# One program for cross and self attention: self attention's loads and norm in the last batch's slots

## The chip, the cores and the metric

The kernel runs on one core of a Trainium2 chip. The metric is the device time of one execution in microseconds (us), lower is better. All times below are us unless marked ns. PE is TensorE (matmul), PEld its weight loads, DVE is VectorE, ACT is ScalarE, POOL is GpSimd, SP is the engine whose queue issues the DMAs.

## The reference

One layer of a perceiver, float32 throughout:

```
x = x + cross(ctx_1024, layernorm(x), mask)    # 16 batches, 64 queries, 1601 keys, 16 heads of 16
x = x + self_attn(layernorm(x))                # 64 tokens a batch, causal, ALiBi, 16 heads of 16
x = x + switch_head(layernorm(x))              # 8 heads of 128, 8 experts, top 2 for values and outputs

cross:  q, k, v = dst @ Wq.T, src @ Wk.T, src @ Wv.T
        out = softmax(q k' + rel_bias[bucket] , masked) v @ Wo.T
self_attn:  softmax(q k' / 4 + slope * (j - i), causal) v @ W_proj.T
layernorm:  (x - mean) / sqrt(var + 1e-5)
```

## The kernel before

The 1024 rows of x are kept in SBUF as NT = 8 tiles of 128 rows (`x1`), so a tile holds two batches. Every engine has a program of its own, written out in order, and the engines meet at semaphores.

**Cross attention** goes over 16 batches and, in each, over 13 tiles of keys (`NKT = 13`, tile 12 has 65 keys). A slot `g = 13 * batch + tile` is one such tile. PE makes its scores in two halves (`pe_scores`), ScalarE turns each half into exps (`act_exp`, into `pT`), and PE multiplies the exps of two tiles at a time with the values (`pe_values`, into the accumulator `psO`). The first two tiles of a batch get the relative bias added by VectorE (`dve_near`). In the same slots the projections of the next batch are made; the list `slots[g]` says which. The last batch has none, so its slots are short: PE and ScalarE are busy there, VectorE and GpSimd are not.

What a batch ends with: VectorE copies the accumulator (`dve_copy_out`), PE sums the row denominators (use `D`, L367), VectorE takes the reciprocal (L485) and multiplies (L489). After every second batch PE projects with Wo (use `Y`, L371), VectorE adds the result to `x1` (L493) and takes its statistics (L495). The uses D and Y share four PSUM banks in rotation (`bank(n)`), and each waits until the use four places ahead of it has been read. SP loads the second copy of the keys, `k2`, for two tiles at a time, at the latest slot that still leaves room (`sp_keys`).

**Self attention** is a pipeline over the 8 tiles, in NT + 6 = 14 steps. Step n makes these uses on PE: X (transpose of the normalised rows, L1052), QK (queries and keys, L1059), and, for tiles begun earlier, scores (L1110 and L1116, of tile n - 1), O (weights times values, L1080, tile n - 3), Y (projection, L1087, tile n - 3), V (values, L1065, tile n - 2), T0 and T1 (transposes of the weights, L1072, tile n - 2), X2 and L (rows and router of the next stage). In the text X0 and QK0 are X and QK of tile 0, S0 is its scores. VectorE does the softmax (L999, L1003), the sums (L1010, L1012), and the output with its norm (L1016 to L1022, and the four operations of `norm_of`, L851 to L857). ScalarE copies out of PSUM (L916, L957, L960, L927), does the exp (L967), and the logarithm and exp of the norm (L990, L992). GpSimd multiplies the weights by the inverse sums (L883) and makes the normalised rows (L877 for `x1`, L889 for the stage after).

Before its first step the stage needs the norm of all eight tiles of `x1` (DVE L1025 to L857, ACT L929 to L933), the loads of the weights `a_w`, of the constants `alibi`, `parity` and `ident2` and of the output weights, the ALiBi constant cut into two parts (ACT L935, DVE L1030), and zeroed buffers (POOL L1228, L896).

The two stages are two programs (`nc.Block()`). The second starts on every engine when the first is over on all, and its buffers lie where those of the first lay.

Of the kernel before, what the change touches and what calls it, by code (L numbers as in the profile page):

```python
# [9 lines left out]
F32 = mybir.dt.float32  # L10
# [7 lines left out]
P = 128  # L18
# [6 lines left out]
TK = 1601  # L25
# [65 lines left out]
def cross_attention(nc, d, s, sb, sem):  # L91
# [17 lines left out]
    q2 = sb("q2", [P, 2, HG, 4 * TQ], F32R)
# [5 lines left out]
    pT = sb("pT", [P, PTR, H * TQ], F32)  # L115
    oT = sb("oT", [P, DM], F32)
    oR = sb("oR", [P, DM], F32)
    oN = sb("oN", [P, HG, 2 * TQ], F32)
# [42 lines left out]
    o_copied, o_norm = sem("o_copied"), sem("o_norm")  # L161
# [299 lines left out]
    def dve_use(v, use):  # L461
# [29 lines left out]
        elif kind == "Y":  # L491
            v.wait_ge(work_full, n + 1)
            v.tensor_tensor(x1[:, j // 2, :], bank(n)[:, 0:DM], x1[:, j // 2, :], ALU.add).then_inc(y_out, 1)  # L493
            v.wait_ge(y_out, j // 2 + 1)
            v.bn_stats(s["stats1"][:, j // 2, :], x1[:, j // 2, :])  # L495
# [93 lines left out]
    with nc.Block() as block:  # L589
        @block.sync  # L590
        def _(sp):
            sp.dma_start(m16, d["mask"]).then_inc(ld_mask, 16)
            sp.dma_start(wkv[:, 0, :, :], d["xWkT"].rearrange("(k p) f -> p k f", p=P)).then_inc(ld_w, 16)
            sp.dma_start(wkv[:, 1, :, :], d["xWvT"].rearrange("(k p) f -> p k f", p=P)).then_inc(ld_w, 16)
            sp_chunk(sp, 0)
            sp.dma_start(ident[:, :], d["c_ident"]).then_inc(ld_id, 16)
            sp.dma_start(x1[:, :, :], d["x"].rearrange("(n p) f -> p n f", p=P)).then_inc(ld_x, 16)
            sp.dma_start(onehot, d["c_onehot"]).then_inc(ld_rb, 16)
            for i in range(PARTS):
                sp.dma_start(rbT[BUCKETS * i:BUCKETS * i + BUCKETS, :], d["rbT"]).then_inc(ld_rb, 16)  # L600
            sp.dma_start(rb_far[:, :], d["rbT"][BUCKETS - 1:BUCKETS, :].to_broadcast([PARTS * BUCKETS, H])).then_inc(ld_rb, 16)
            sp_chunk(sp, 1)
            sp.wait_ge(mrow, 1)
            sp.dma_start(m8[:, :], d["mask"][0:1, :].to_broadcast([P, TK])).then_inc(mask_in, 16)
            sp.dma_start(wq, d["xWqD"].rearrange("(k p) g f -> p k g f", p=P)).then_inc(ld_q, 16)
            sp.dma_start(s["head_rows"][:, :], d["c_head_rows4"]).then_inc(ld_rest, 16)
            sp.dma_start(s["den_rows"][:, :], d["c_den_rows"]).then_inc(ld_rest, 16)
            sp.wait_ge(wo_set, 1)
            wo_view = d["xWoT"].rearrange("(g j e) n -> j e g n", j=4, e=DK)
            for j in range(4):  # L610
                sp.dma_start(s["woP"][32 * j:32 * j + DK, :, :], wo_view[j]).then_inc(ld_rest, 16)
            sp_chunk(sp, 2)
# [1178 lines left out]
```

## Time and profile before

| | |
|---|---|
| median of 3 runs | 1358.71 us (1358.13 to 1359.66) |
| the profiled execution's own time | 1362.14 us |
| its span, first to last instruction | 1360.4 us |
| mean granted clock of PE, 1.0 is full | 0.983 |
| busy: PE, PEld | 1296.3 (95%), 1117.0 (82%) |
| busy: DVE, ACT, POOL | 971.6 (71%), 825.9 (61%), 633.7 (47%) |
| the two programs meet at | 833.6 of the span |
| clock in tenths, 40 slices of 34.0 | 9979999999999999999999996999999999999999 |

A timeline row has the start and the length in us, engine, line, operation, output and inputs, and the count of instructions that were merged; in brackets it has how long the engine idled before it and what ended that. A matmul of float32 counts as two records. The slice with clock 6 begins at 816.

### The profile page before, as it was taken

What the parts mean: (1) busy time and instruction counts of PE and PEld (TensorE: products, weight loads), DVE (VectorE), ACT (ScalarE), POOL (GpSimd) and SP (SyncE); (2) the same over time, 40 slices, a digit from 0 to 9 for tenths busy, and PEclk for the clock granted to TensorE, in tenths of its full rate; (3) what the DMA queues carried; (4) which work ended last, traced back from release to release, by engine and by line L of the source; (5) the groups of instructions that cost most, each with busy time, mean ns of one, the idle gap of its engine ahead of it and who ended that gap; (6) DMA issues with size and microseconds to landing.
All of it is one profiled execution on the core that took longest, in us unless ns stands there. A gap on an engine that the chain in (4) does not pass through costs nothing. (4 is left out here: it accounts for less than half of the span.)

```text
span 1360.4 us, 35930 instructions
## 1 busy us (share of the span) xinstructions
PE 1296.3 (95%) x14426; PEld 1117.0 (82%) x14426; DVE 971.6 (71%) x2490; ACT 825.9 (61%) x1545; POOL 633.7 (47%) x502
## 2 busy tenths in 40 slices
PE   6989999999999999999999995889999999999997
PEld 5579888988988888898898884777788888888885
DVE  7476776677677677657667642778888888888887
ACT  4347767767767767777777773666644444444443
POOL 3634424343443444334344201553276777677764
PEclk9979999999999999999999996999999999999999
DMA  5322233233223233322322224100011101110000
GB/s 133 121 52 75 66 83 84 75 84 77 68 76 84 76 79 87 78 66 78 83 75 69 63 51 163 80 2 1 1 63 62 63 1 62 63 62 1 1 1 32
DMA packets 70405, 86.47 MB, mean 64 GB/s; under 512 B 18416, under 2 KB 57056, under 8 KB 68960
## 3 DMA queue, kind: packets, MB, share of 16 engines
q1 hardware_dynamic: 70240, 84.18, 22.3%
q8 instruction: 115, 1.88, 0.6%
q14 instruction: 50, 0.41, 0.1%
HBM read 54.78 MB, written 3.15 MB: 43 GB/s over the span
## 5 line engine op out<-in xcount | busy, mean ns | idle before, releaser
L458 ACT ACTIVATE pT<-ps,mcols 128x512 f32<-128x512 f32 (+1 forms) x416 | 309.2, 775 | 97.1 <-PE ps L391 56.6
L514 POOL TENSOR_TENSOR cL<-ctx,cH 128x512 fp32r<-128x512 f32 (+1 forms) x64 | 122.9, 1921 | 441.3 <-ACT cH L417 359.4
L470 DVE TENSOR_TENSOR kHL<-ps,kHL 64x512 fp32r<-64x512 f32 (+2 forms) x256 | 146.6, 572 | 191.1 <-ACT kHL L430 186.5
L477 DVE CUSTOM_DVE_ANT_0 ps<-ps,mneg 128x512 f32<-128x512 f32 (+1 forms) x384 | 231.8, 650 | 33.7 <-PE ps L354 31.4
L390 PE MATMUL ps<-qh,kHL 128*128 128x256 f32 (+1 forms) x832 | 219.6, 287 | 0.1
L391 PE MATMUL ps<-q,k 128*128 128x256 f32 (+1 forms) x832 | 215.3, 281 | 0.0
L354 PE MATMUL ps<-kHL,qh 128*128 128x512 f32 (+2 forms) x512 | 175.2, 375 | 7.5 <-issue 4.2
L1556 ACT ACTIVATE f_part<-late_ps,f_gate 128x256 f32<-128x256 f32 x256 | 107.4, 471 | 111.4 <-PE late_ps L1682 99.6
L1511 POOL TENSOR_TENSOR f_acc<-f_acc,f_part 128x512 f32<-128x512 f32 x128 | 165.6, 1294 | 14.3 <-ACT f_part L1556 14.2
L1575 DVE SCALAR_TENSOR_TENSOR f_vh<-late_ps,f_gate,f_vh 128x128 f32<-128x128 f32 x448 | 157.2, 351 | 20.8 <-DVE f_vh L1575 0.5
L390 PEld LDWEIGHTS ps<-qh,kHL 128*128 128x128 f32 (+1 forms) x832 | 154.2, 185 | 8.0 <-ACT pT L458 1.6
L430 ACT ACTIVATE kHL<-ps 64x512 fp32r<-64x512 f32 (+2 forms) x256 | 127.5, 498 | 53.4 <-PE ps L341 48.9
L391 PEld LDWEIGHTS ps<-q,k 128*128 128x128 f32 (+1 forms) x832 | 154.0, 185 | 7.0
L1589 DVE SCALAR_TENSOR_TENSOR x<-late_ps,f_gate,x 128x256 f32<-128x256 f32 x256 | 123.4, 482 | 24.3 <-PE late_ps L1682 19.7
L348 PE MATMUL ps<-wH,cH 128*128 128x256 f32 (+1 forms) x416 | 119.2, 286 | 0.0
L348 PE MATMUL ps<-wL,cH 128*128 128x256 f32 (+1 forms) x416 | 118.4, 285 | 0.0
L348 PE MATMUL ps<-wH,cL 128*128 128x256 f32 (+1 forms) x416 | 118.4, 285 | 0.0
L354 PEld LDWEIGHTS ps<-kHL,qh 128*128 128x128 f32 x512 | 92.8, 191 | 29.1 <-DVE mx L477 11.1
L405 PE MATMUL ps<-pT,V 128*17 128x64 f32 x6656 | 114.7, 220 | 0.1
L405 PEld LDWEIGHTS ps<-pT,V 128*17 128x17 f32 x6656 | 95.3, 97 | 21.3 <-issue 15.1
L1649 PE MATMUL late_ps<-f_vH,f_xH 128*128 128x512 f32 x256 | 105.8, 413 | 0.0
L1682 PE MATMUL late_ps<-f_oH,f_cH 128*128 128x512 f32 x256 | 100.5, 393 | 2.5 <-DVE x L1589 2.4
(198 smaller groups left out, 2867.3 us busy)
## 6 DMA issues: line engine op xcount, KB each, us to landing
k<-kHL SPq DMA_DIRECT2D x192, 128.0 KB, 2.4
ctx<-in_ctxT SPq DMA_DIRECT2D x32, 512.0 KB, 4.4
vraw<-in_vw SPq DMA_DIRECT2D x8, 1024.0 KB, 5.1
oraw<-in_ow SPq DMA_DIRECT2D x8, 1024.0 KB, 7.1
ctx<-in_ctxT SPq DMA_DIRECT2D x16, 321.0 KB, 4.1
ctx<-in_ctxT SPq DMA_DIRECT2D x16, 256.0 KB, 4.1
m<-in_mask SPq DMA_DIRECT2D x16, 200.1 KB, 4.1
q_store<-pT SPq DMA_DIRECT2D x2, 1024.0 KB, 5.4
```

The costliest lines, as they stand in the source:

```text
L348: mm = pe.matmul(bank(n)[0:kw, z * DM:z * DM + DM], a[:, r, k, a0:a0 + kw], b[:, 1, k, :], start=(q == 0), stop=(q == len(prods) - 1))
L354: mm = pe.matmul(bank(n)[:, 0:w], qh[:, j % QR, i // 2, (i % 2) * P:(i % 2) * P + P], kHL[par][:, i // 2, k0:k0 + w], start=True, stop=True)
L390: pe.matmul(o, kHL[b % 2][:, h, a:a + kw], qh[:, b % QR, h, :], start=True, stop=False, skip_group_check=True)
L391: mm = pe.matmul(o, k2[:, at, h, col:col + kw], q2[:, b % 2, h, :], start=False, stop=True, skip_group_check=True)
L405: mm = pe.matmul(psO[r:r + DK + 1, x * TQ:x * TQ + TQ], V[b % 2][0:kw, t, h, :], pT[0:kw, g % PTR, h * TQ:h * TQ + TQ], start=(t == 0 and ...
L430: act.activation(kHL[par][rows, 2 * i + g, k0:k0 + w], bank(n)[rows, 0:w], ACT.Copy).then_inc(k_hi, 1)
L458: act.activation(pT[0:kw, g % PTR, c], psS[0:kw, u % 3, :], ACT.Exp, bias=s["mcols"][0:kw, 1, t, b:b + 1], scale=s["mcols"][0:kw, 0, t, b: ...
L470: v.tensor_tensor(kHL[par][other, 2 * i + g, k0:k0 + w], bank(n)[rows, 0:w], kHL[par][rows, 2 * i + g, k0:k0 + w].bitcast(F32), ALU.subtra ...
L477: v.tensor_tensor_reduce(bank(n)[:, 0:w], bank(n)[:, 0:w], bias, 1.0, -3e38, ALU.add, ALU.max, mx[:, par, i, c:c + 1]).then_inc(maxed, 1)
L1511: pool.tensor_tensor(acc[:, t, :, :], acc[:, t, :, :], part[:, x, :, :], ALU.add).then_inc(acc_step, 1)
L1575: v.scalar_tensor_tensor(out=vh[:, r, :], in0=src, scalar=gate_of(h, t, 0, e), in1=vh[:, r, :], op0=ALU.mult, op1=ALU.add).then_inc(v_step, 1)
L1589: v.scalar_tensor_tensor(out=x2[:, t, :], in0=bankU[k % 3][:, e * DM:e * DM + DM], scalar=gate_of(h, t, 1, 2 * k + e), in1=x2[:, t, :], op ...
```

## The change

Cross attention and self attention become one program, so that an engine goes on to the next stage when its own part is over. For that the buffers get one address plan, in which the parts of self attention that are needed early lie over buffers that the last batch uses no more (`kHL0`, `V0`, `ctx`, `cH`, `cL` and smaller ones; the last batch has an odd number). PSUM becomes one tensor, with the accumulator in bank 3 and the shared banks in 4 to 7. `spent` and `over` are the waits that stand for "the buffer is free". ScalarE loads the table set with both exp and logarithm at the start of cross attention (L665 before), in place of the one with exp alone, and no other at the boundary.

```diff
@@ cross attention, SP: loads behind the keys of three slots of the last batch
             if is_slot(g + 2) and batch_tile(g + 2)[1] % 2 == 0:
                 sp_keys(sp, g + 2)
+            if g + 2 in (NKT * (B - 1) + 6, NKT * (B - 1) + 8, NKT * (B - 1) + 10):
+                loads(sp, (g + 2 - NKT * (B - 1) - 6) // 2)
@@ cross attention, ScalarE
-            act.preload_act_table_set("exp_and_others")
+        act.preload_act_table_set("natural_log_exp_and_others")
...
+            if g == NKT * (B - 1) + 6:
+                norms(act)
@@ cross attention, VectorE
+            if g == NKT * (B - 1) + 3:
+                norms(v)
@@ cross attention, PE: without the last D and Y, which last_use makes
-            for g in range(FIRST, LAST + 1):
+        for g in range(FIRST, NKT * B + 1):
+    def last_use(pe, kind):
+        pe_use(pe, (B - 1, 0, kind, 0))
+    def spent(eng):
+        eng.wait_ge(s_full, 2 * (NKT * (B - 1) + 2))
+        eng.wait_ge(near_added, 4 * B)
+    def over(eng):
+        eng.wait_ge(exp_out, 2 * NKT * B)
+        eng.wait_ge(pv_done, NKT * B)
+        eng.wait_ge(y_out, B // 2)
@@ self attention, SP
+    def sp_loads(sp, n):
+        if n == 0:
+            cross["spent"](sp)
+            (a_w, parity, ident2)
+        elif n == 1:
+            (alibi)
+        else:
+            (wproj)
     def sp_program(sp):
-        (a_w, parity, ident2, alibi, wproj)
+        cross["over"](sp)
         (sel, qkw, rank, route, experts of heads 0 and 1)
@@ self attention, GpSimd: after the zeroing, which now waits for spent
-        norm_rows(0)
         pool.wait_ge(small_in, 32)
         pool.tensor_copy(ident2R[:, :], ident2[:, :]).then_inc(ident2_ready, 1)
+        pool.wait_ge(alibi_in, 16)
+        pool.tensor_copy(alibiR[:, :], alibi).then_inc(alibi_hi, 1)
+        pool.wait_ge(alibi_hi, 1)
+        pool.tensor_tensor(alibiR[64:128, :], alibi[64:128, :], alibiR[64:128, :].bitcast(F32), ALU.subtract).then_inc(alibi_lo, 1)
+        pool.wait_ge(alibi_lo, 1)
+        norm_rows(0)
@@ self attention, ScalarE
+    def act_norms(act, part):
+        n = (slice(0, NT - 1), slice(NT - 1, NT))[part]
+        act.wait_ge(n1, (NT, NT + 6)[part])
+        act.activation(rstd1[:, n], ve1[:, n], ACT.Ln).then_inc(n1_log, 1)
+        act.wait_ge(n1_log, 2 * part + 1)
+        act.activation(rstd1[:, n], rstd1[:, n], ACT.Exp, scale=-0.5).then_inc(n1_log, 1)
         for step in range(STEPS):
+            if step == 3:
+                act_norms(act, 1)
@@ self attention, VectorE: dve_norms has the seven tiles of batches 0 to 13, last_variance tile 7
         for step in range(STEPS):
+            if step == 1:
+                last_variance(v)
+            if step == 4:
+                norm_of(v, 4, mv1, ve1[:, NT - 1:NT], rstd1[:, NT - 1:NT], newt[:, NT - 1:NT], n1, NT + 6, n1_log)
@@ self attention, PE
+            elif i:
+                pe.wait_ge(*((cross["row_sums"], B - 1), (cross["row_sums"], B), (cross["rows_out"], B // 2))[i - 1])
...
                 use(kind, n)
+                if step == 0:
+                    cross["last_use"](pe, "D" if kind == "X" else "Y")
```

In the diff, words in brackets stand for the DMAs of these tensors, whose lines are as before. Three places of the new order follow.

PE at the boundary, before. The accumulator's last values (L405) are followed by D, by Y, and after the branch to the second program by X0, QK0, X1 and S0.

```order
L391 MATMUL ps<-q2,k2 65x256
L405 MATMUL ps<-pT,V1 17x64 x48
L367 MATMUL ps<-oT,den_rows 128x256
L371 MATMUL ps<-woP,oN 128x256 x4
L589 UNCONDITIONAL_BRANCH
L1634 UNCONDITIONAL_BRANCH
L1052 MATMUL late_ps<-ident,a_xn 128x128 x2
L1059 MATMUL late_ps<-a_xs,a_w 128x128 x8
L1052 MATMUL late_ps<-ident,a_xn 128x128 x2
L1110 MATMUL late_ps<-a_alibiR,a_ident2R 128x256 x4
```

PE at the boundary, now:

```order
L400 MATMUL ps<-q2,k2 65x256
L414 MATMUL ps<-pT,V1 17x64 x48
L1111 MATMUL ps<-ident,a_xn 128x128 x2
L376 MATMUL ps<-oT,den_rows 128x256
L1118 MATMUL ps<-a_xs,a_w 128x128 x8
L380 MATMUL ps<-woP,oN 128x256 x4
L1111 MATMUL ps<-ident,a_xn 128x128 x2
L1170 MATMUL ps<-a_alibiR,a_ident2R 128x256 x4
L1176 MATMUL ps<-f_pT,a_qs 64x128 x16
```

X0 (L1111) stands ahead of D (L376), and QK0 (L1118) between D and Y (L380).

VectorE from the output of tile 0 to the softmax of tile 3, before. These are the end of step 3 and the start of step 4.

```order
L1010 TENSOR_REDUCE a_rs<-f_pT 128x16
L1012 RECIPROCAL a_rs<-a_rs 128x16
L851 SCALAR_TENSOR_TENSOR a_newt<-a_ve2,a_rstd2 128x1
L853 TENSOR_TENSOR a_newt<-a_newt,a_rstd2 128x1
L855 TENSOR_SCALAR a_newt<-a_newt 128x1
L857 TENSOR_TENSOR a_rstd2<-a_rstd2,a_newt 128x1
L999 TENSOR_REDUCE a_mx<-late_ps 128x16
```

The same place of VectorE now:

```order
L1070 TENSOR_REDUCE a_rs<-f_pT 128x16
L1072 RECIPROCAL a_rs<-a_rs 128x16
L881 SCALAR_TENSOR_TENSOR a_newt<-a_ve2,a_rstd2 128x1
L883 TENSOR_TENSOR a_newt<-a_newt,a_rstd2 128x1
L885 TENSOR_SCALAR a_newt<-a_newt 128x1
L887 TENSOR_TENSOR a_rstd2<-a_rstd2,a_newt 128x1
L881 SCALAR_TENSOR_TENSOR a_newt<-a_ve1,a_rstd1 128x1
L883 TENSOR_TENSOR a_newt<-a_newt,a_rstd1 128x1
L885 TENSOR_SCALAR a_newt<-a_newt 128x1
L887 TENSOR_TENSOR a_rstd1<-a_rstd1,a_newt 128x1
L1059 TENSOR_REDUCE a_mx<-ps 128x16
```

The four operations for the norm of tile 7 (`a_rstd1`) stand between the norm of the output of tile 0 (`a_rstd2`) and the softmax.

SP in the last batch, now. Before, the keys (L564 then) came without a break, and all loads behind them.

```order
L573 DMA k2<-kHL1 64x2x256 x8
L892 DMA a_w<-in_aWT 128x2x768
L893 DMA a_parity<-in_c_parity 128x2
L894 DMA a_ident2<-in_c_ident2 128x128
L573 DMA k2<-kHL1 64x2x256 x2
L896 DMA f_pT<-in_c_alibi 128x1024
L573 DMA k2<-kHL1 64x2x256 x2
L898 DMA f_pT<-in_aPT 128x2x256
L573 DMA k2<-kHL1 64x2x65 x2
L902 DMA sel<-in_selT 128x2x128
```

Three loads of self attention stand between the keys of tiles 6 to 12 of the last batch; the load of `sel` and all after it wait for the last Y's addition.

## Rows read from the trace of the kernel before

**Rows 1.** Timeline of PE (start us, us, engine line op tiles) around the boundary.
```profile
823.14 1.79 PE L405 MATMUL ps<-pT,V 128*17 128x64 f32 x96
...
825.57 0.67 PE L367 MATMUL ps<-oT,den_rows 128*128 128x256 f32 x2 [0.64 <-DVE oT L508]
...
828.64 3.75 PE L371 MATMUL ps<-woP,oN 128*128 128x256 f32 x8 [2.40 <-DVE oN L489]
...
843.12 3.78 PE L1059 MATMUL late_ps<-a_xs,a_w 128*128 128x128 f32 x16 [4.46 <-ACT a_xs L916]
...
848.25 0.71 PE L1110 MATMUL late_ps<-a_alibiR,a_ident2R 128*128 128x256 f32 x4 [0.93 <-ACT f_pT L960]
...
849.51 2.05 PE L1059 MATMUL late_ps<-a_xs,a_w 128*128 128x128 f32 x16
```

**Rows 2.** Timeline of ScalarE at the boundary.
```profile
833.59 1.28 ACT L929 ACT_TABLE_LOAD   x1 [9.13 <-PEq L589]
```

**Rows 3.** DMA issues, 795 to 845: size, median us from issue to landing.
```profile
k<-kHL SPq DMA_DIRECT2D x11, 128.0 KB, 2.4
...
a_w<-in_aWT SPq DMA_DIRECT2D x1, 768.0 KB, 4.6
...
f_pT<-in_c_alibi SPq DMA_DIRECT2D x1, 512.0 KB, 6.7
```

**Rows 4.** Windows: length, busy of each engine, granted clock, DMA.
```profile
824.00:828.00 4.00, 1.54 (x51) 0.82 (x38) 2.15 (x2) 0.46 (x1) 0.00 (x0) 0.87 0.00 0
...
871.40:875.70 4.30, 3.36 (x62) 2.81 (x58) 3.72 (x11) 4.19 (x12) 1.42 (x3) 1.00 0.00 0
...
905.40:908.80 3.40, 1.27 (x39) 0.93 (x37) 2.22 (x3) 2.37 (x8) 2.58 (x2) 1.00 0.00 0
...
908.00:912.00 4.00, 3.41 (x27) 2.98 (x16) 3.79 (x7) 1.58 (x3) 1.86 (x2) 0.61 0.01 4
```

**Rows 5.** Timeline of PE: Y of an earlier batch.
```profile
771.81 1.89 PE L371 MATMUL ps<-woP,oN 128*128 128x256 f32 x8
```

**Rows 6.** Timelines of SP and of ScalarE in the last batch.
```profile
808.70 1.24 SPq L564 DMA_DIRECT2D k<-kHL  x2
...
818.33 2.78 ACT L458 ACTIVATE pT<-ps,mcols 128x512 f32<-128x512 f32 x4 [0.58 <-PE ps L391]
...
821.69 2.77 ACT L458 ACTIVATE pT<-ps,mcols 128x512 f32<-128x512 f32 x4 [0.58 <-PE ps L391]
```

**Rows 7.** Timeline of all engines, steps 3 to 5 of self attention.
```profile
865.98 0.20 ACT L990 ACTIVATE a_rstd<-a_ve 128x1 f32<-128x1 f32 x1
...
867.53 1.23 DVE L999 TENSOR_REDUCE a_mx<-late_ps 128x16 f32<-128x1024 f32 x1
...
867.54 1.22 POOL L889 TENSOR_SCALAR a_xn<-x,a_mv,a_rstd 128x256 f32<-128x256 f32 x1 [4.18 <-DVE a_rstd L857]
...
868.73 1.90 POOL L883 TENSOR_TENSOR f_pT<-f_pT,a_rs 128x1024 f32<-128x1024 f32 x1
...
871.35 1.07 ACT L967 ACTIVATE f_pT<-f_pT 128x1024 f32<-128x1024 f32 x1
...
875.85 0.65 PE L1080 MATMUL late_ps<-f_pT 128*32 128x64 f32 x32 [1.09 <-issue]
```

**Rows 8.** Line L853 (ns min/median/max), then timeline of VectorE and GpSimd.
```profile
L853 DVE TENSOR_TENSOR a_newt<-a_newt,a_rstd x9: 158/159/1824, 835.6 to 918.7; 128x1 f32<-128x1 f32 x8, 128x8 f32<-128x8 f32 x1
...
879.75 1.22 POOL L877 TENSOR_SCALAR a_xn<-x,a_mv,a_rstd 128x256 f32<-128x256 f32 x1
...
880.52 0.15 DVE L1022 TENSOR_SCALAR a_ve<-a_mv 128x1 f32<-128x1 f32 x1
...
906.75 1.90 POOL L883 TENSOR_TENSOR f_pT<-f_pT,a_rs 128x1024 f32<-128x1024 f32 x1
...
906.84 1.82 DVE L853 TENSOR_TENSOR a_newt<-a_newt,a_rstd 128x1 f32<-128x1 f32 x1
```

**Rows 9.** The page's group of the exps (busy, mean ns | idle before).
```profile
L458 ACT ACTIVATE pT<-ps,mcols 128x512 f32<-128x512 f32 (+1 forms) x416 | 309.2, 775 | 97.1 <-PE ps L391 56.6
```

More of the change, by code:

```diff
@@ new lines, in cross_pe @@
+    def cross_pe(pe):
+        for use in lead:
+            if len(use) == 2:
+                pe_ahead(pe, use)
+            else:
+                pe_use(pe, use)
+        pe.wait_ge(q_out, 8)
+        pe.wait_ge(dN_out, 4)
+        for g in range(FIRST, NKT * B + 1):
+            first, half = (len(slots[g]) + 3) // 4, (len(slots[g]) + 1) // 2
+            if is_slot(g):
+                pe_scores(pe, g, 0)
+            for use in slots[g][:first]:
+                pe_use(pe, use)
+            if is_slot(g):
+                pe_scores(pe, g, 1)
+            for use in slots[g][first:half]:
+                pe_use(pe, use)
+            for n in values_in(g):
+                pe_values(pe, n)
+            for use in slots[g][half:]:
+                pe_use(pe, use)
@@ L836, in bank @@
     def bank(use):
-        return s["late_ps"][:, 4 + place[use] % 4, :]
+        return s["late_ps"][:, 4 + (cross["uses"] + place[use]) % 4, :]
     def bank_read(i):
@@ L993, in act_program, with dve_norms, last_variance @@
             beside(step)
+    def dve_norms(v):
+        v.wait_ge(cross["stats_out"], NT - 1)
+        for n in range(NT - 1):
+            v.bn_aggr(mv1[:, n, :], s["stats1"][:, n, :]).then_inc(n1, 1)
+        v.wait_ge(n1, NT - 1)
+        v.tensor_scalar(ve1[:, 0:NT - 1], mv1[:, 0:NT - 1, 1], EPS, None, ALU.add).then_inc(n1, 1)
+        norm_of(v, 2, mv1, ve1[:, 0:NT - 1], rstd1[:, 0:NT - 1], newt[:, 0:NT - 1], n1, NT, n1_log)
+    def last_variance(v):
+        v.wait_ge(cross["stats_out"], NT)
+        v.bn_aggr(mv1[:, NT - 1, :], s["stats1"][:, NT - 1, :]).then_inc(n1, 1)
+        v.wait_ge(n1, NT + 5)
+        v.tensor_scalar(ve1[:, NT - 1:NT], mv1[:, NT - 1:NT, 1], EPS, None, ALU.add).then_inc(n1, 1)
     def dve_program(v, beside):
@@ L1485, in _ @@
         def _(sp):
+            cross["sp"](sp, s["att_loads"])
             heads_sp(sp)
@@ L1501, in _ @@
         def _(pool):
+            cross["pool"](pool)
+            cross["spent"](pool)
             heads_pool(pool)
@@ L1531, in _ @@
         def _(act):
+            cross["act"](act, s["att_act_norms"])
             heads_act(act)
@@ L1635, in _ @@
         def _(pe):
+            cross["pe"](pe)
             turn = heads_pe(pe)
```

404 lines of the change are left out of this document (186 added, 218 removed).

## The prediction

> **What bounds the kernel now.** I read the page first, then the timeline of every engine around the boundary between cross and self attention, then the same for steps 3 to 5 of self attention, then the windows for TensorE's clock. TensorE (PE) is the bound on both sides of the boundary, and the boundary is one long hole in it. The last values of the last batch end at 823.14 + 1.79 = 824.93. The row sums follow (825.57), then the projection Y (828.64), and only at 849.51 does the second QK of self attention start, from where the steps run in a pipeline [rows 1]. Between them stands a chain through other engines: reciprocal, normalisation, Y, a table load of ScalarE (1.28) [rows 2], the norm, its rows on GpSimd, and the constants that are loaded only after the old block is over. The first QK alone took 3.78 [rows 1]. The ALiBi constant lands 6.7 after its issue [rows 3]. PE's clock is at half (1.2 GHz) in most of it: the mean is 0.87 over 824 to 828, with the fall near 827, after 0.67 of work in the 2 us since 824.93 [rows 1, 4]. Y took 3.75 there, while the same eight records took 1.89 at full clock (2.4 GHz) in an earlier batch [rows 1, 5].
>
> **Part 1: loads, zeroing, ALiBi split and seven of the eight norms move into the last batch.** On SP the projection weights (768 KB) and two small loads stand behind the keys of tiles 6 and 7, ALiBi behind those of tiles 8 and 9, issued at 808.70 + 1.24 [rows 6]. With its old delay of 6.7, which it had behind those 768 KB, ALiBi lands at 816.6 at the latest [rows 3]. GpSimd then needs the cast, the subtraction and the first rows: with 1.90 as bound for each of the first two (its operation of 1024 columns at 868.73) and 1.22 for the rows it is done at 821.6, 3.3 before PE asks for them [rows 1, 7]. Cost on the path: 0. The keys of tiles 8 and 9 now stand behind 768 KB. The period of two tiles is 821.69 - 818.33 = 3.36, so the pair of keys ahead is out by about 806.6, and the weights, 4.6 after it, are in at 811.2. The keys are issued at 808.7 and land 2.4 later, at worst 2 more. The exps of tiles 9 and 10 start at 818.33, so those of tile 8 near 816.3 and its scores at 815 or later [rows 3, 6]. Cost 0, bound 2. The two small operations of the norm enter ScalarE's queue after tile 6, where it idles 0.58 for PE in each period of two tiles [rows 6]. Each takes 0.20 (865.98) [rows 7]. So they fit: 0, bound 0.4.
>
> **Part 2: first queries and keys between the last uses.** PE's new order is X0, row sums, QK0, Y, X1, S0, QK1. X0 fits in the 0.64 in which PE waited for the copy of the output, and QK0 (2.05 at full clock, as at 849.51) fits in the 2.40 in which it waited for the normalisation [rows 1]. Nothing on the chain to 828.64 changes: copy, row sums, reciprocal, multiplication. Y starts at 828.64 and takes 1.89, so it ends at 830.5 [rows 5]. X1's two transposes overlap Y's tail (0; bound 0.4). S0 then takes 848.25 to 849.51 = 1.26 until QK1, its queries and keys being long copied. QK1 starts at 831.8 instead of 849.51: **-17.7** [rows 1]. VectorE has to do Y's addition, statistics and the last variance before S0's softmax. They are short and run beside X1 and S0, so 0. From QK1 on the chain QK, copies, scores is the old one.
>
> **Part 3: the eighth norm inside the steps.** (a) ScalarE gets its two small operations in step 3 ahead of the copies of the turned weights, for which O waits on PE. ScalarE is the chain there: +**0.4** [rows 7]. (b) VectorE gets four operations of 128x1 in step 4 ahead of the softmax (867.53). They are short, 0.16 in the median of L853, but they start when GpSimd has just begun a row of its own: 867.54 for 1.22, then 868.73 for 1.90 [rows 7, 8]. The trace has such a meeting: the same operation L853 took 1.82 instead of 0.16 at 906.84, until GpSimd's operation of 906.75 was over [rows 8]. So the first of the four slips in (at 867.5, where the softmax stood), the second waits until 868.8, the third is a TENSOR_SCALAR of 128x1, which the row at 880.52 shows at 0.15 under a busy GpSimd (879.75 to 880.97) [rows 8], and the fourth waits until 870.63. The softmax starts at 870.7 instead of 867.53; its result is ready 2.5 later, at 873.2, and ScalarE's exp, which started at 871.35, waits: **+1.8**. ScalarE is busy 4.19 of the 4.30 from there on to the next turned copies [rows 4], so nothing wins it back. The bounds are 0 (all four run free: 867.53 + 0.65 + 2.5 = 870.7 is in time for 871.35) and 3.1 (the third is held too, the fourth until the end of GpSimd's next 1.22, at 871.9).
> The row at 880.52 is the one against which I weighed a rule. The Trainium skill ("SBUF — State Buffer", section "Who interferes with whom") has VectorE and GpSimd share a port pair as an exclusive lock, which a tensor_tensor with two SBUF inputs needs against a GpSimd read, and which a tensor_scalar can need too. By the rule read so, the third operation is held and the sum is 1.3 worse; by the row it is not, and I take the row.
>
> **Part 4: the clock.** In part 3 PE's wait before the O at 875.85 grows from 1.1 to 2.9 [rows 7]. From 905.4 to 908.8 PE is busy 1.27 of 3.4, and the granted clock over 908 to 912 is 0.61 [rows 4]. That is 4 x 0.39 / 0.5 = 3.1 at half, which costs at most 1.6 of work, and part of such a fall would lie in the wait itself. I take **+0.8**, the middle of 0 and 1.6.
>
> **Sum**: -17.7 + 0.4 + 1.8 + 0.8 = -14.7. The profiled execution's own time is 1362.1 (span 1360.4), so its like becomes 1347.4 with a span of 1345.7. Its 3.4 above the median of 1358.7 is in both, so for the median: 1358.7 - 14.7 = **1344.0**. The rest of the change (addresses in SBUF, other PSUM banks for the same uses, one block instead of two, one table load less at 833.59, which is on the chain already counted) I put at 0, hidden or without a row that prices it.
>
> **Rivals.**
> - *The port costs nothing* (20%). The four operations slip through, or GpSimd starts its row later. -17.7 + 0.4 = -17.3: 1341.4. For it: the lock needs the meeting within 0.1 us, and part 3(a) shifts things. Against it: (a) shifts both engines alike.
> - *The third operation is held too* (8%): +1.3 on the sum, 1345.3.
> - *The clock falls at the boundary all the same* (17%). It fell there before. Now X0 and QK0 fill the holes before Y (idle 0.64 + 2.40 then, some 0.8 left now), which speaks against it. For it: the values of the last batch are narrow matmuls (128*17). QK0 and Y would take 3.8 each while it lasts, as in their old rows, and a fall as long as that of 908 to 912 costs at most 1.6: 1345.6 [rows 1, 4].
> - *Something in the last batch is late* (3%): keys behind the weights, or X0, which now stands at the head of PE's queue, so that the row sums queue behind it. Each us beyond the slack of 3.3 costs one: 2 to 5 make 1346 to 1349.
> - *Slower than before* (2%). The exps of cross attention now run from the table set that has the logarithm too. There are 416 of 0.775, and ScalarE idles 97.1 before them, 0.233 each [rows 9]. If an exp cost more by 0.27 (cover 0.233, plus 14.7/416 = 0.035), the gain is gone, and from there each further 0.01 costs 4.2 us: at 0.30, 1372. Against it: the exp of 1024 columns at 871.35 runs in that set already and takes 1.07, less than twice 0.775 [rows 7].
>
> **How the numbers follow.** The likeliest case has 50% (port 1.8, clock 0 to 1.6: 1343.2 to 1344.8). The range from 1340.5 to 1347.5 takes in the case without the port (less 0.9 for the dip at 908 to 912, which may fall otherwise) and the falls of the clock added to the likeliest; outside lie late loads and the slower case, and part of a double fall. A change of over 0.2% (2.7 us) is what a measurement of this kernel can tell. All cases but the last are faster by more than that: faster 0.97, same 0.01, slower 0.02.
>
> **What would show it.** The profile after should have: PE busy at full clock through 825 to 835, with Y in about 1.9; QK1 at about 832; no table load at the boundary; GpSimd's first rows done before 822; in step 4 the second norm operation at 1 us or more and the fourth near 1.6, and exp late by 1.8; a wait of about 3 us before that step's O. Wrong would be: X0 that waits for its rows, keys that come after 815, scores of the last batch more than 3.4 apart per pair of tiles, or four norm operations of 0.16 each.

## The result, and the profile after

| | before | after |
|---|---|---|
| median | 1358.88 us (4 executions) | 1340.01 us (1339.23 to 1341.19, 4 executions) |
| the profiled execution, its span | 1362.14, 1360.4 | 1341.19, 1339.4 |
| mean granted clock | 0.983 | 0.990 |

The ratio is 0.9854, 95% interval 0.9842 to 0.9866: the kernel is 1.5% faster, some 19 to 20 us. The profiled execution of before is 3.3 above its median and that of after 1.2, so the spans differ by 21.0 and the medians by 18.9. The forecast was 1344.0 with a range down to 1340.5; the measured time is 0.5 below the range. On two other chips the two kernels gave the ratios 0.9854 (0.9837 to 0.9871) and 0.9849 (0.9834 to 0.9865).

PE at the boundary, in the timeline of the kernel after; it answers to [rows 1].

```profile
820.26 1.80 PE L414 MATMUL ps<-pT,V 128*17 128x64 f32 x96
821.99 0.44 PE L1111 MATMUL ps<-ident,a_xn 128*128 128x128 f32 x2
822.91 0.59 PE L376 MATMUL ps<-oT,den_rows 128*128 128x256 f32 x2 [0.49 <-DVE oT L517]
823.34 1.95 PE L1118 MATMUL ps<-a_xs,a_w 128*128 128x128 f32 x16
825.91 1.97 PE L380 MATMUL ps<-woP,oN 128*128 128x256 f32 x8 [0.62 <-DVE oN L498]
...
827.85 0.72 PE L1170 MATMUL ps<-a_alibiR,a_ident2R 128*128 128x256 f32 x4
...
829.12 2.05 PE L1118 MATMUL ps<-a_xs,a_w 128*128 128x128 f32 x16
```

The windows of the same stretch (busy time of PE, PEld, DVE, ACT, POOL, granted clock, DMA) answer to [rows 4].

```profile
820.00:824.00 4.00, 3.44 (x109) 2.87 (x108) 0.88 (x2) 1.97 (x4) 1.85 (x2) 1.00 0.00 0
824.00:828.00 4.00, 3.38 (x23) 2.97 (x22) 1.82 (x3) 1.11 (x3) 0.00 (x0) 1.00 0.02 4
```

Look for X0 in the first hole, QK0 in the second, Y at 1.97, and a granted clock of 1.00 all through. From the end of the last values to QK1 it took 849.51 - 824.93 = 24.58 before and takes 829.12 - 822.06 = 7.06 now. In seven more profiles with the old order at the boundary (all of them runs below) it takes 23.55 to 24.96, in seven more with the new order 6.92. So the gain of this stretch is 16.5 to 18.0.

GpSimd in the last batch (timeline), and two loads (DMA issues).

```profile
814.58 1.04 POOL L937 CAST a_alibiR<-f_pT 128x1024 fp32r<-128x1024 f32 x1 [2.81 <-DMA f_pT<-in_c_alibi]
815.70 2.38 POOL L939 TENSOR_TENSOR a_alibiR<-f_pT,a_alibiR 64x1024 fp32r<-64x1024 f32 x1
818.20 2.43 POOL L914 TENSOR_SCALAR a_xn<-x,a_mv,a_rstd 128x256 f32<-128x256 f32 x2
```

```profile
a_w<-in_aWT SPq DMA_DIRECT2D x1, 768.0 KB, 7.5
f_pT<-in_c_alibi SPq DMA_DIRECT2D x1, 512.0 KB, 6.9
```

The first rows are ready at 818.20 + 1.22 = 819.42, 2.6 before PE wants them. The loads land later behind each other than before [rows 3]. GpSimd waits for them (2.81 ahead of its CAST), PE does not.

Step 4 of self attention, VectorE and GpSimd, which answers to the third and fourth row of [rows 7].

```profile
847.42 0.15 DVE L881 SCALAR_TENSOR_TENSOR a_newt<-a_ve,a_rstd 128x1 f32<-128x1 f32 x1
...
847.61 1.22 POOL L926 TENSOR_SCALAR a_xn<-x,a_mv,a_rstd 128x256 f32<-128x256 f32 x1 [4.65 <-DVE a_rstd L887]
847.61 0.18 DVE L883 TENSOR_TENSOR a_newt<-a_newt,a_rstd 128x1 f32<-128x1 f32 x1
847.82 0.15 DVE L885 TENSOR_SCALAR a_newt<-a_newt 128x1 f32<-128x1 f32 x1
848.01 0.16 DVE L887 TENSOR_TENSOR a_rstd<-a_rstd,a_newt 128x1 f32<-128x1 f32 x1
848.09 1.22 DVE L1059 TENSOR_REDUCE a_mx<-ps 128x16 f32<-128x1024 f32 x1
...
848.79 1.90 POOL L920 TENSOR_TENSOR f_pT<-f_pT,a_rs 128x1024 f32<-128x1024 f32 x1
...
851.42 1.06 ACT L1012 ACTIVATE f_pT<-f_pT 128x1024 f32<-128x1024 f32 x1
```

The first of the four small operations ends before GpSimd's TENSOR_SCALAR begins, the second starts with it, and the third and the fourth lie inside. All take 0.15 to 0.18, and so they do in the eight other profiles that have them in this place. The O of this step waits no longer than before (its row has 1.09 in the brackets, as in [rows 7]):

```profile
855.91 0.65 PE L1139 MATMUL ps<-f_pT 128*32 128x64 f32 x32 [1.09 <-issue]
```

VectorE's addition of the first Y of self attention, before and then after; the table below uses it as a mark.

```profile
864.05 0.43 DVE L1016 TENSOR_TENSOR x<-late_ps,x 128x256 f32<-128x256 f32 x1 [1.41 <-PE late_ps L1087]
```

```profile
844.11 0.42 DVE L1076 TENSOR_TENSOR x<-ps,x 128x256 f32<-128x256 f32 x1 [1.88 <-PE ps L1146]
```

Where the 21.0 between the two spans lie, stretch by stretch:

| stretch | before | after | difference | forecast |
|---|---|---|---|---|
| to the end of the last values | 824.93 | 822.06 | -2.87 | 0 |
| from there to QK1 | 24.58 | 7.06 | -17.52 | -17.7 |
| QK1 to the addition of the first Y of self attention (864.05, now 844.11) | 14.54 | 14.99 | +0.45 | +0.4 |
| from there to the O of the forecast's part 4 (875.85, now 855.91) | 11.80 | 11.80 | 0 | +1.8 + 0.8 |
| from there to the end | 484.55 | 483.49 | -1.06 | 0 |

0.5 of the first line lies ahead of the first batch's end, where profiles of one and the same kernel differ by more than that. The last line can't be told from none: from the last addition of Y to the end of the span it took 444.6 in two profiles of the kernel before and 447.0 in one of a kernel with the same instructions there (banks_only, below).

### The profile page after: what moved, and what is told of

It reads as the page before. It is cut to its first block, busy times and chain, and to the rows that moved or that the text cites. A ratio compares the mean times of both kernels' runs of the same rounds, so it can differ in the third digit from the quotient of the medians.

```text
span 1339.4 us, 35932 instructions
## 1 busy us (share of the span) xinstructions
PE 1289.3 (96%) x14426; PEld 1111.1 (83%) x14426; DVE 969.0 (72%) x2494; ACT 823.8 (62%) x1545; POOL 637.1 (48%) x504
## 4 chain that ended last, share of the span: by engine, by line
PE 79%; DVE 13%; issue 4%; ACT 3%; POOL 1%; DVEq 0%; ACTq 0%; POOLq 0%
PE ps L1752 12%; PE ps L1719 12%; PE ps L350 11%; PE ps L357 8%; PE ps L414 8%; PE ps L363 7%; PE ps L399 6%; PE ps L400 6%; DVE kHL L479 3%; DVE ps L486 1%; PE ps L370 1%; ACT kHL L439 1%; PE ps L1731 1%; PE ps L380 1%; DVE ps L511 1%
## 5 line engine op out<-in xcount | busy, mean ns | idle before, releaser
L1624 ACT ACTIVATE f_part<-ps,f_gate 128x256 f32<-128x256 f32 x256 | 107.4, 471 | 111.7 <-PE ps L1752 99.9
L1644 DVE SCALAR_TENSOR_TENSOR f_vh<-ps,f_gate,f_vh 128x128 f32<-128x128 f32 x448 | 157.3, 351 | 20.5
L1658 DVE SCALAR_TENSOR_TENSOR x<-ps,f_gate,x 128x256 f32<-128x256 f32 x256 | 123.4, 482 | 25.0 <-PE ps L1752 20.1
L363 PEld LDWEIGHTS ps<-kHL,qh 128*128 128x128 f32 x512 | 92.0, 189 | 29.7 <-DVE mx L486 11.5
L1719 PE MATMUL ps<-f_vH,f_xH 128*128 128x512 f32 x256 | 105.7, 413 | 0.0
L1752 PE MATMUL ps<-f_oH,f_cH 128*128 128x512 f32 x256 | 100.9, 394 | 2.1 <-DVE x L1658 1.9
```

What stands on the lines that cost most here:

```text
L363: mm = pe.matmul(bank(n)[:, 0:w], qh[:, j % QR, i // 2, (i % 2) * P:(i % 2) * P + P], kHL[par][:, i // 2, k0:k0 + w], start=True, stop=True)
L1644: v.scalar_tensor_tensor(out=vh[:, r, :], in0=src, scalar=gate_of(h, t, 0, e), in1=vh[:, r, :], op0=ALU.mult, op1=ALU.add).then_inc(v_step, 1)
L1719: mm = pe.matmul(psV[:, 2 * r + x, :], a[:, k, t * P:t * P + P], b[par][:, k, 512 * x:512 * x + 512], start=(q == 0), stop=(q == 5))
L1752: mm = pe.matmul(bankU[k % 3], a[:, t % 2, :], b[par][:, 512 * k:512 * k + 512], start=(q == 0), stop=(q == 2))
```

## The experiments

### What the rest of the change is worth: addresses and banks

The forecast put the new addresses and banks at nothing, and the kernel after gained in every batch of cross attention. One kernel makes the new bank order alone, one the new SBUF order of all buffers alone, both in two blocks with the old order of instructions; with them ran both kernels unchanged.

```diff
@@ banks_only
-    psS, psW, psO = ps[:, 0:3, :], ps[:, 3:7, :], ps[:, 7, :]
+    psS, psO, psW = ps[:, 0:3, :], ps[:, 3, :], ps[:, 4:8, :]
@@ addresses_only: SBUF in the order of after
+    kHL1, k2, qh, q2, pT, oT, oR, oN, identr, head_rows, wH, wL, dT, dN, ctx, V0, cH, cL, kHL0, ...
```

> The kernel before, once more, for a second profile of it. In the first one cross attention took 0.19 us more per batch than in the kernel after (-0.52 at the first batch's end, -3.02 at the fifteenth's). Theory chance: the first profile of before was a slow execution (1362.1 against a median of 1358.9), and this one reaches the same batch 1 to 3 us earlier. Theory layout (addresses or banks): this one is as the first, 0.19 per batch slower than after, whatever its own time.

> The kernel before with the accumulator in PSUM bank 3 and the shared banks 4 to 7 in cross attention, nothing else. Theory banks: the cross part gains 0.19 us per batch, some 2.5 in all, ratio 0.998. Theories addresses and chance: ratio 1.000 within 0.0007.

> The kernel before with the new order of buffers in SBUF, in two blocks as before and with the old banks. Theory addresses: ratio 0.998, 0.19 us less per batch. Theories banks and chance: 1.000 within 0.0007.

> The kernel after, for a narrower interval and a second profile. Ratio 0.986. In step 4 the four operations of the last norm at 0.15 to 0.18 each again if GpSimd's TENSOR_SCALAR never holds VectorE off; a wait of 1 us or more in one of them if the first profile was luck.

Measured: the kernel before 1360.83 (23 executions); banks_only 1359.66, ratio 0.9997 (0.9986 to 1.0008); addresses_only 1357.66, ratio 0.9977 (0.9968 to 0.9987), so 3.1 less; the kernel after 1340.58, ratio 0.9854 (0.9837 to 0.9871). The banks do nothing that shows, the addresses give 1.8 to 4.4.

The trace says where. VectorE's copy of the accumulator marks each batch. Its row for the stretch 440 to 580 (ns min/median/max, start of the first and of the last of three copies) gives the time of two batches: 571.0 - 474.9 = 96.1 before, 568.6 - 472.9 = 95.7 after, 567.8 - 472.2 = 95.6 in addresses_only.

```profile
L508 DVE COPY oT<-ps x3: 414/414/414, 474.9 to 571.0; 128x256 f32<-128x256 f32 x3
```

```profile
L517 DVE COPY oT<-ps x3: 415/415/415, 472.9 to 568.6; 128x256 f32<-128x256 f32 x3
```

```profile
L517 DVE COPY oT<-ps x3: 414/414/415, 472.2 to 567.8; 128x256 f32<-128x256 f32 x3
```

From the 3rd to the 15th copy a batch takes 47.44 to 47.47 in the four profiles with the old addresses and the old or new banks, one padded kernel among them, and 47.22 to 47.28 in all eleven with the new order of buffers: 0.2 a batch, no overlap. And the operation that got faster is the value projection, 1248 matmuls. Here is one of its three parts before, then after (ns min/median/max):

```profile
L348 PE MATMUL ps<-wL,cH x416: 277/282/416, 17.4 to 794.1; 128*128 128x256 f32 x128, 128*65 128x256 f32 x11
```

```profile
L357 PE MATMUL ps<-wL,cH x416: 276/277/415, 17.4 to 791.1; 128*128 128x256 f32 x128, 128*65 128x256 f32 x11
```

These matmuls overlap (they last 0.28 and start 0.12 apart), so a duration alone doesn't say what it costs. Counted in PE's timeline from the start of one matmul to the start of the next, the value projection takes 9.132 of a batch before and 8.895 after (3rd to 15th copy): 0.24 less, and all other matmuls together 0.06 more. That is the gain of the batch. The matmuls of the scores did not change (medians of 281 in both).

### Is it the 64 byte line, or which buffers?

wH, wL, cH and cL began 32 bytes past a multiple of 64 before and on a multiple after. Three kernels shift buffers by one or more unused ones of 32 bytes.

```diff
@@ before_one_pad (base: before) and after_weights_off (base: after, there named pad1): ahead of wH
+    sb("pad0", [P, 8], F32)
@@ after_all_aligned (base: after): one ahead of k2, one ahead of wH, one ahead of qs
```

> The kernel before with one unused buffer of 32 bytes a partition ahead of the weights of cross attention: wH, wL, cH, cL, k2, qh, q2 and V move from 32 bytes past a multiple of 64 to a multiple of 64, pT and kHL1 the other way; nothing else changes. Theory of the 64 byte line: the matmuls of the value projection (their median was 282 ns before and 277 to 279 with the new addresses, 1248 of them) fall to 278, which is worth 1248 x 0.0035 = 4.4, and as qh and q2 are now on the line too, the two matmuls of the scores (medians 281, 1664 of them) could fall by up to 3 ns: 1354 or less, at best 1350. Theory of the distance between buffers (or of the other new places): a shift of all by 32 bytes changes nothing, 1358.7, medians 282.

> The kernel after with one unused buffer of 32 bytes ahead of wH: wH, wL, ctx, cH, cL and kHL0 lie 32 bytes past a multiple of 64, as they did before; the places are otherwise those of after. Theory of the 64 byte line: the matmuls of the value projection are back at a median of 282 ns, the time is 3 to 4.4 above that of after: 1343 to 1344.5. Rival (where the buffers lie, not the line): medians 278 and 1340.

> The kernel after with three unused buffers of 32 bytes, so that all large buffers of cross attention (k2, qh, q2, pT, oT, oN too) lie on a multiple of 64. Theory of the 64 byte line for every moving operand: the score matmuls with qh and q2 (1664, medians 281) fall by 3 ns, 5 less: 1335. If the line matters only for the value projection (its stationary operand starts inside a row of 512 columns), nothing more comes: 1340.

Measured: before_one_pad 1360.09 against 1360.40, ratio 0.9997 (0.9988 to 1.0007), medians 282, 47.45 a batch: nothing. after_weights_off 1340.97, medians 280 to 281, 47.28 a batch, of which the value projection takes 8.93 from start to start. after_all_aligned 1339.40, medians 278 to 279, 47.24 a batch, where its theory had 1335. So a shift by 32 bytes brought the medians most of the way back to 282 and the batches not at all: the median is a poor measure here, the time from start to start a good one. The line is not what made the batches shorter; it may be worth 0.03 a batch, which these runs don't tell from none.

Then two swaps of buffers of equal size in the kernel before, alone and together.

```diff
@@ swap_w: byte at which the buffers begin in a partition
-    wH, wL: 26656    q2: 187744
+    wH, wL: 187744   q2: 26656
@@ swap_c
-    cH, cL: 89376    pT: 208384
+    cH, cL: 208384   pT: 89376
@@ swap_both: both
```

> The kernel before, in which the weights wH and wL of the value projection and the buffer q2 (both 8192 bytes a partition) have changed places: the weights lie at 187744 instead of 26656. One look, read by the trace: the period of two batches (47.2 + 48.9 = 96.1 in every run with the old places, 95.7 in every run with the new) and the median of the value projection's matmuls (282 old, 277 to 279 new). Theory that the place of the moving operand decides: 278 and 95.7. Rival, the place of cH and cL decides: 282 and 96.1.

> The kernel before, in which cH and cL and the buffer pT (both 16384 bytes a partition) have changed places: cH lies at 208384 instead of 89376, pT at 89376. Theory that the place of the stationary operand decides: 278 and 95.7 for two batches. Rival (the weights decide): 282 and 96.1.

> The kernel before with both swaps of places (wH and wL with q2, cH and cL with pT). The period of two batches was 96.11 with the old places, 95.87 with the weights moved, 95.98 with cH and cL moved, 95.69 with the new places of after. If the two effects add, it is 95.74. If it is the distance between the operands that counts, it can be anywhere, above 96 too.

Measured, one profile each, from the 3rd to the 15th copy of the accumulator:

| | a batch | value projection, from start to start | its medians, ns |
|---|---|---|---|
| old places (before) | 47.44 | 9.13 | 282 to 283 |
| swap_w | 47.35 | 9.03 | 279 |
| swap_c | 47.40 | 9.02 | 280 |
| swap_both | 47.50 | 9.17 | 281 |
| new places (after) | 47.26 | 8.90 | 277 to 278 |

Each swap alone gains part, both together nothing. Neither theory came out, nor does the sum of the two effects. So these two pairs of buffers have no good place of their own; what counts is a combination of places. Which one stays open. The single times (1363.41, 1357.58, 1362.87) tell nothing at this size.

### The order on PE, with the loads still early

```diff
@@ order_undone (base: after), PE's step 0
+            if step == 0:
+                cross["last_use"](pe, "D")
+                cross["last_use"](pe, "Y")
...
-                if step == 0:
-                    cross["last_use"](pe, "D" if kind == "X" else "Y")
```

> The kernel after with the last D and the last Y ahead of X0 and QK0 on PE, as before the change; the early loads and norms stay. Theory: Y keeps its place (825.91 to 827.88), then X0 at 827.9, its copy, QK0 at 828.7 to 830.8, its copies until 832.0, S0, and QK1 at 833.3 instead of 829.12: +4.2, so 1344.5. Rival (the clock): PE has 0.6 of work in the 3 us before Y and falls to half as it did before the change; then QK0 and Y take 3.8 each and it is +7 to +8. Rival (the order is worth nothing once the loads are early): 1340.3.

Measured: 1346.92 (1346.13 to 1347.96), ratio 0.9893 (0.9876 to 0.9909) where after has 0.9854: by the ratios 5.3 slower than after, by the medians 6.3 to 7.0 (after had 1339.97 to 1340.58 in its three measurements). PE's timeline, then a window:

```profile
816.87 1.80 PE L414 MATMUL ps<-pT,V 128*17 128x64 f32 x96
...
822.59 3.78 PE L380 MATMUL ps<-woP,oN 128*128 128x256 f32 x8 [2.61 <-DVE oN L498]
826.17 0.64 PE L1111 MATMUL ps<-ident,a_xn 128*128 128x128 f32 x2
827.38 3.75 PE L1118 MATMUL ps<-a_xs,a_w 128*128 128x128 f32 x16 [0.58 <-issue]
...
833.75 2.05 PE L1118 MATMUL ps<-a_xs,a_w 128*128 128x128 f32 x16
```

```profile
824.00:828.00 4.00, 3.42 (x11) 2.46 (x10) 1.19 (x4) 0.38 (x1) 1.02 (x1) 0.50 0.00 1
```

QK1 comes 833.75 - 818.67 = 15.08 behind the last values instead of 7.06, so 8.0 later, and from QK1 to the addition of the first Y of self attention another 0.95 is lost. The whole shows less. In this profile the first batch ends at 135.8, 3.0 earlier than in that of after; the end of the first batch moves between 135.8 and 139.3 over all profiles, and the runs don't say why. The clock falls to 1.2 GHz, and Y, QK0 and X0 take (3.78 - 1.97) + (3.75 - 1.95) + (0.64 - 0.44) = 3.8 more; the other 4.2, by subtraction, is work that stands in line again, as the theory had it. The rival of the clock holds on top of it. X0 and QK0 in the holes did two things, and the second, that PE kept full clock, is about as large as the first.

### The early loads

```diff
@@ loads_behind_the_exps (base: after), SP
-                if g + 2 in (...): loads(sp, ...)
+        sp.wait_ge(exp_out, 2 * NKT * B)       # all exps of cross attention
+        for n in range(3):
+            sp_loads(sp, n)
```

> The kernel after with the loads of the weights, of ALiBi and of the small constants issued when the last exp of cross attention is over (about 820.6) instead of in three slots of the last batch. Theory: ALiBi lands at about 830, GpSimd needs 4.7 for its parts and the first rows, so X0 starts at 834.8 instead of 821.99, and as the row sums, QK0 and Y queue behind it on PE, everything is 12.8 late: 1353, and with a clock that falls in the long wait up to 1357. Rival: what was early was not needed so early (slack of more than 2.6), and it is +10 or less.

Measured: 1353.14 (1352.29 to 1353.57), ratio 0.9940 (0.9925 to 0.9955), by the ratios 11.7 above after and by the medians 12.6 to 13.2, as the first theory has it. PE, and the window ahead of it:

```profile
818.81 1.06 PE L414 MATMUL ps<-pT,V 128*17 128x64 f32 x44
831.36 0.69 PE L1115 MATMUL ps<-ident,a_xn 128*128 128x128 f32 x2 [11.49 <-POOL a_xn L918]
831.84 1.06 PE L376 MATMUL ps<-oT,den_rows 128*128 128x256 f32 x2
832.70 3.60 PE L1122 MATMUL ps<-a_xs,a_w 128*128 128x128 f32 x16
```

```profile
828.00:832.00 4.00, 0.64 (x3) 0.64 (x4) 0.00 (x0) 0.00 (x0) 3.89 (x3) 0.50 0.00 0
```

Against the last values, GpSimd's first rows are ready 14.1 later than in after (830.08 + 1.22 - 819.87 = 11.43 behind their end, in after 2.64 ahead of it) and X0 starts 11.5 later: late rows are paid one for one beyond the slack of 2.6. The row sums queue behind X0 as the forecast's rival feared, and QK1 comes 839.27 - 819.87 = 19.4 behind the last values, 12.3 later than in after. The last 0.8 of that goes with the clock, which is at half (QK0 takes 3.60 instead of 1.95). The theory's 12.8 was partly luck: against the last values, ALiBi came 1.3 sooner than it had it (GpSimd's CAST, which waits for it, starts at 826.5), and the clock made up for 0.8. With the new order on PE, then, late loads take back 12.3 of the 17.5. Together with the 8.0 of order_undone that is more than 17.5, so the two halves of the change overlap and can't be added.

### What VectorE waits for beside GpSimd

```diff
@@ sixteen_fillers (base: after), VectorE
             if step == 4:
+                for i in range(16):
+                    v.tensor_tensor(spare[:, i:i + 1], ve1[:, 0:1], rstd1[:, 0:1], ALU.mult)
                 norm_of(v, 4, mv1, ...)
```

> The kernel after with 16 extra tensor_tensor operations of 128x1 on VectorE in step 4, ahead of the four of the norm of tile 7, so that the later ones meet GpSimd's TENSOR_TENSOR of 1024 columns (848.79 to 850.69 in after) and not only its TENSOR_SCALAR (847.61 to 848.83). Theory (only GpSimd's operation with two tensors holds VectorE's): those under the TENSOR_SCALAR take 0.16 each, the first that starts after 848.8 takes up to 1.9 and ends with GpSimd's, the softmax begins at 850.8 to 852 instead of 848.09, and the time is 2 to 3 above after's: 1342 to 1343.5. Rival (VectorE's small operations are never held in this place): all take 0.16, the softmax begins at 849.6 to 850.9, and the time is 0.5 to 1.5 above after's.

Measured: 1342.80 (1342.02 to 1343.54), 2.8 above after on the same chip (1339.97). VectorE and GpSimd:

```profile
845.64 1.44 DVE L1090 TENSOR_TENSOR a_spare<-a_ve,a_rstd 128x1 f32<-128x1 f32 x16
847.01 0.15 DVE L882 SCALAR_TENSOR_TENSOR a_newt<-a_ve,a_rstd 128x1 f32<-128x1 f32 x1
847.19 1.75 DVE L884 TENSOR_TENSOR a_newt<-a_newt,a_rstd 128x1 f32<-128x1 f32 x1
848.98 0.15 DVE L886 TENSOR_SCALAR a_newt<-a_newt 128x1 f32<-128x1 f32 x1
849.16 0.30 DVE L888 TENSOR_TENSOR a_rstd<-a_rstd,a_newt 128x1 f32<-128x1 f32 x1
849.39 1.21 DVE L1060 TENSOR_REDUCE a_mx<-ps 128x16 f32<-128x1024 f32 x1
```

```profile
845.83 1.22 POOL L927 TENSOR_SCALAR a_xn<-x,a_mv,a_rstd 128x256 f32<-128x256 f32 x1 [4.64 <-DVE a_rstd L888]
847.01 1.91 POOL L921 TENSOR_TENSOR f_pT<-f_pT,a_rs 128x1024 f32<-128x1024 f32 x1
```

The sixteen overlap and take 1.44 in all, 0.15 each in the median, thirteen of them under GpSimd's TENSOR_SCALAR; one, which starts 0.19 behind the start of that, takes 0.37. The first TENSOR_TENSOR that starts inside GpSimd's TENSOR_TENSOR takes 1.75 and ends at 848.94, when that ends (848.92). The last one, 0.25 behind the start of GpSimd's next TENSOR_SCALAR, takes 0.30. So the theory holds for the two operations that the experiment sets side by side, but for a short hold near the start of GpSimd's, and exp starts 2.1 later against the last values (851.90 - 818.62 = 33.28, in after 851.42 - 820.26 = 31.16).

The theory's word "only" does not hold. In two other profiles VectorE's norm of seven tiles happens to meet GpSimd's work on ALiBi: a CAST, which has one input, held a TENSOR_TENSOR of VectorE to its end (0.94 instead of 0.17, in best), and a TENSOR_TENSOR of GpSimd held a TENSOR_SCALAR of VectorE, which has one input itself (2.23 instead of 0.17, in after_all_aligned).

```profile
810.48 1.04 POOL L940 CAST a_alibiR<-f_pT 128x1024 fp32r<-128x1024 f32 x1 [2.96 <-DMA f_pT<-in_c_alibi]
810.60 0.94 DVE L890 TENSOR_TENSOR a_rstd<-a_rstd,a_newt 128x7 f32<-128x7 f32 x1
```

```profile
811.55 2.37 POOL L942 TENSOR_TENSOR a_alibiR<-f_pT,a_alibiR 64x1024 fp32r<-64x1024 f32 x1
811.72 2.23 DVE L888 TENSOR_SCALAR a_newt<-a_newt 128x7 f32<-128x7 f32 x1
```

So the count of GpSimd's inputs does not decide. What makes its TENSOR_SCALAR the one that lets VectorE through stays open.

### The eighth norm off the chain, and the best version

```diff
@@ norm_in_step_2 (base: after), ScalarE
-            if step == 3:                      # ahead of weights_turned
-                act_norms(act, 1)
...
                 copy(("X", n), ...)
+            if step == 2:
+                act_norms(act, 1)
@@ best: this and the three pads of after_all_aligned
```

> The kernel after with the two ScalarE operations of the eighth norm moved from step 3, where they stand ahead of the copies of the turned weights, to step 2 behind the copy of X, where ScalarE then waits 2.34 for QK. Theory: they were on the chain (0.46 of it), so 0.45 less: 1339.6, and in the trace the addition of Y of tile 0 comes 0.45 sooner against the last values. Rival: another wait ends there last, and nothing changes.

> The kernel after with the eighth norm's two ScalarE operations in step 2 and all large buffers of cross attention on a multiple of 64 bytes. Both alone gave 1339.4 and 1339.6 (4 executions each), after 1340.0 and 1340.6. The first is shown in the trace (0.47 less on the chain), the second only in the times: together 1338.9 if it is real, 1339.8 if only the norm counts. Faster than after by 0.5 to 1.3.

> The kernel after unchanged, on the same chip as the others of this call: 1340.3, with a period of 95.67 for two batches, and with the two norm operations 0.47 on the chain.

Measured: norm_in_step_2 1339.63, ratio 0.9846 (0.9832 to 0.9861); best 1340.12 (1338.77 to 1342.25), ratio 0.9853 (0.9835 to 0.9871); after beside best 1339.97 (1339.41 to 1341.98), 0.9849 (0.9834 to 0.9865). PE's last values and VectorE's addition of the first Y, in norm_in_step_2 and then in control_after_2:

```profile
818.74 1.80 PE L414 MATMUL ps<-pT,V 128*17 128x64 f32 x96
...
841.99 0.42 DVE L1076 TENSOR_TENSOR x<-ps,x 128x256 f32<-128x256 f32 x1 [1.42 <-PE ps L1146]
```

```profile
818.85 1.79 PE L414 MATMUL ps<-pT,V 128*17 128x64 f32 x96
...
842.56 0.42 DVE L1076 TENSOR_TENSOR x<-ps,x 128x256 f32<-128x256 f32 x1 [1.88 <-PE ps L1146]
```

841.99 - 818.74 = 23.25 against 842.56 - 818.85 = 23.71: the 0.46 are off the chain, in the trace. As a time they can't be told from none with executions that spread over 1.5 to 3.5. best was expected 0.5 to 1.3 below after and came out level with it, and no version here is shown to beat the changed kernel.

## Why the prediction came out wrong

By its own steps:

- **Part 1, loads and seven norms, cost 0:** right in the cost. The first rows were ready 2.6 ahead of the end of the last values, where 3.3 was to be the least: the bound was too tight, as GpSimd's subtraction took 2.38 and not at most 1.90. The slack covered it. The norm's two operations took 0.22 and 0.21 in ScalarE's idle time.
- **Part 2, -17.7:** right in mechanism and size, -17.5 in this pair of profiles, 16.5 to 18.0 over all. order_undone and loads_behind_the_exps each take back a part of it. The forecast named the clock as a rival and gave the reason against it (the holes are filled); order_undone shows that the clock does fall when they aren't. It priced that rival too low: 1.6, from a fall elsewhere, where QK0 and Y at 3.8 each in its own rows make 3.6, and order_undone has 3.8.
- **Part 3a, +0.4:** right, +0.45, and norm_in_step_2 takes it away again.
- **Part 3b, +1.8: the step that failed.** It took the one meeting that it had found, 1.82 at 906.84 beside GpSimd's TENSOR_TENSOR of 906.75 [rows 8], as the price beside GpSimd's TENSOR_SCALAR of 867.54 [rows 7]. So the second operation was priced by a row with another operation of GpSimd beside it. The third had the same fault the other way: it was let through beside GpSimd's TENSOR_TENSOR by a row beside a TENSOR_SCALAR (880.52), and in after_all_aligned a TENSOR_SCALAR of VectorE was held 2.23 in such a place. Measured: 0, since the second ran in 0.18 beside GpSimd's TENSOR_SCALAR, and all four were over (848.17) before its TENSOR_TENSOR began (848.79). The trace of before had the fitting row, and it was overlooked: a TENSOR_TENSOR of VectorE with two SBUF inputs under the same TENSOR_SCALAR of GpSimd.

```profile
919.36 1.32 POOL L889 TENSOR_SCALAR a_xn<-x,a_mv,a_rstd 128x256 f32<-128x256 f32 x1 [0.69 <-DVE a_rstd L857]
...
920.08 0.42 DVE L1285 TENSOR_TENSOR a_w<-f_gpick,rank 128x256 f32<-128x256 f32 x1
```

  It took 0.42, as its neighbours without GpSimd beside them, and GpSimd's took 1.32 instead of 1.22. The Trainium skill ("SBUF — State Buffer", section "Who interferes with whom") says that a VectorE instruction with two SBUF inputs contends with a GpSimd instruction that reads SBUF. The rows here agree for GpSimd's TENSOR_TENSOR (1.75 and 1.82 instead of 0.16) and its CAST (0.94 instead of 0.17) and not for its TENSOR_SCALAR (0.15 to 0.18, twice 0.30 and 0.37), and the measurement decides. The rival "the port costs nothing" (20%, 1341.4) is what happened.
- **Part 4, +0.8:** failed with 3b, since the longer wait on which it rested did not come. PE's wait stayed at 1.09.
- **The rest of the change at 0:** failed, by 1.8 to 4.4. The banks are 0 and the new addresses 3.1 (addresses_only; 2.9 by the end of the last values in the two profiles, of which 0.5 lies ahead of the first batch's end). The forecast called this "without a row that prices it" and gave it neither a chance nor a part of the range, which an unpriced term should have had.
- **The exp's table set** (2%): nothing. The exps take 775 ns in both [rows 9]; the page's group of after:

```profile
L467 ACT ACTIVATE pT<-ps,mcols 128x512 f32<-128x512 f32 (+1 forms) x416 | 309.1, 775 | 96.2 <-PE ps L400 56.0
```

Put together: -17.5 + 0.45 + 0 + 0 - 3.1 = -20.2; the ratio says 18.2 to 21.5 and the medians 18.9. It took both misses to leave the range. With 3b and part 4 at 0 and nothing else changed the forecast is 1341.4, and with the addresses alone it is 1344.0 - 3.1 = 1340.9, both above 1340.5.

## What to carry to other kernels

A wait is priced by a row in which both sides are the same operations as in the new place, not by the nearest row of one side alone. Filling a hole on PE with work from beyond a boundary pays twice where the clock falls in the empty hole, as it did here: once for the work (4.2) and once for the clock (3.8). And a change that moves buffers has a term for that: compare the time of one batch in both traces first, since a period that repeats 16 times shows 0.2 that the total hides. And count a faster matmul from start to start, not by its duration.

## What the runs showed of the hardware

- VectorE's TENSOR_TENSOR of 128x1 in SBUF is held to the end of a GpSimd TENSOR_TENSOR of 128x1024 (1.75 to 1.83 instead of 0.16, all 19 meetings in the profiles here). Beside a GpSimd TENSOR_SCALAR it takes 0.15 to 0.18, but for two that started 0.19 and 0.25 behind GpSimd's start (0.37 and 0.30).
- A GpSimd CAST of 128x1024 held VectorE's TENSOR_TENSOR of 128x7 (0.94 instead of 0.17) and its SCALAR_TENSOR_TENSOR of 128x7 (0.88 instead of 0.17), and a GpSimd TENSOR_TENSOR held VectorE's TENSOR_SCALAR of 128x7 (2.23 instead of 0.17). Each meeting was seen once.
- The places of buffers in SBUF alone changed the matmuls of one projection from 282 to between 277 and 279 ns in the median, from 9.13 to 8.90 a batch counted from start to start, and the whole by 0.23%. A shift by 32 bytes left the time of a batch as it was, and each of two swaps changed it in part, but not both together. The Trainium skill ("SBUF — State Buffer", section "Who interferes with whom") says that PE waits on no other engine for SBUF. The runs don't show a wait on another engine either, only that the same matmuls take longer with other operand places; the cause stays open.
- With the row sums alone in the 3.9 us between the last values and Y, PE ran Y at 1.2 GHz (3.78 instead of 1.97); with X0 and QK0 there the granted clock stayed at 1.00.
